# Unused products on TensorE in the first round of a fused audio-tower kernel

## What was changed

A new kind of step, `w`, is put into `PE_START` at 227 places; without the letters `w` the string is the old one. Each step is one float16 product of 128 x 504 into bank 2 of `pf`, between two experts, from weights that are already in SBUF; nothing reads its result. If experts were finished since the last such step, it first waits until VectorE has emptied the bank. The other engines, `PE_ROUND` and `PE_END` are unchanged.

```diff
-PE_START = ("qqqqqqqaaaaaaqaaqaaaaaaaaaaaaaaalaaaaaahhhhahaoqhoqhoohhohohhoohqhqooqoohalhooooaaaalalllaaaqqla"
-            "laalalalaalalalaallaalaallalallalaalahhlhlqalhhlooahhqlhoholohhlhooahqlolqllolhhlollllololholqll"
-            "hohhlhloo")
+PE_START = ("qqqqqwwwwwwwwwwwwwwwwwqwwwwwqwwwwwwwwwwwwwwwwwwwwwwwwwawwawwwawwwawwwawwwaqwwwawwwaqwwwwwawwwwwa"
+            "wwawawwwawwawwawwwwawwaawwwwwwwawwwawwwawwwwwaalawwwwwwwwwwwwwwwwwawwwwwaaaahhwwwwwhhahaoqhoqhw"
+            "oohhohohhoohqhqooqoohalhoowwwwwwooawwwwwwwwwawwwawwwalwawwwllwwwwlawwwwwwwwwawwwaqqlalwwawwawwww"
+            "lawlalaalalalawallawwwalaallawwwwwwlawwlwwwlawwlaawwlahhlhwwlqalhhlooahhqlhoholohhlhowwwwwwoahql"
+            "owwwwwwlqwlwlolhhlllollolowwlholqllhohhlhloo")
...
     in_order(start, {
+        "w": unused or repeat(None),
...
+            def unused():
+
+
+                evicted = 0
+                for i, part in enumerate(PE_START):
+                    if part != "w":
+                        continue
+                    experts = PE_START[:i].count("o") // CHUNKS0
+                    if experts > evicted:
+                        pe.wait_ge(F["gated"], n(experts))
+                        evicted = experts
+                    nc.tensor.matmul(pf[:, 2, 0:TOK], W("up1", 0, 128)[0], W("up1", 0, TOK)[0], start=True, stop=True)
+                    yield
```

More of the change, by code:

```diff
@@ L1 @@
 from contextlib import ExitStack, contextmanager
-from itertools import chain
+from itertools import chain, repeat
 import numpy as np
@@ L186 @@
            "loohlloohhhlollhlhhhlohoohhoohohohohhoohohhohohohhhhoooohohoohhohhohooooohoo")
-PE_START = ("qqqqqqqaaaaaaqaaqaaaaaaaaaaaaaaalaaaaaahhhhahaoqhoqhoohhohohhoohqhqooqoohalhooooaaaalalllaaaqqla"
-            "laalalalaalalalaallaalaallalallalaalahhlhlqalhhlooahhqlhoholohhlhooahqlolqllolhhlollllololholqll"
-            "hohhlhloo")
+PE_START = ("qqqqqwwwwwwwwwwwwwwwwwqwwwwwqwwwwwwwwwwwwwwwwwwwwwwwwwawwawwwawwwawwwawwwaqwwwawwwaqwwwwwawwwwwa"
+            "wwawawwwawwawwawwwwwawwaawwwwwwwawwwawwwawwwwwaalawwwwwwwwwwwwwwwwwawwwwwaaaahhwwwwwhhahaoqhoqhw"
+            "oohhohohhoohqhqooqoohalhoowwwwwwooawwwwwwwwwawwwawwwalwawwwllwwwwlawwwwwwwwwawwwaqqlalwwawwawwww"
+            "lawlalaalalalawallawwwalaallawwwwwwlawwlwwwlawwlaawwlahhlhwwlqalhhlooahhqlhoholohhlhowwwwwwoahql"
+            "owwwwwwlqwlwlolhhlollllolowwlholqllhohhlhloo")
 PE_ROUND = ("llhhoahhaohaolohallhooloqholahhoahoahoalhhalholahloalaolalhoalloalhallaqaolahlahlhaolahloolhhqll"
@@ L211, in in_order, with run_rounds @@
             next(parts[part])
-def run_rounds(queries_and_keys, first_attention, second_attention, hidden, output, orders):
+def run_rounds(queries_and_keys, first_attention, second_attention, hidden, output, orders, unused=None):
     start, middle, end = orders
@@ L1689, in output @@
                 last.then_inc(F["hid_used"], 1)
+            def unused():
[9 more added lines that the diff above has]
+                    yield
             run_rounds(softmax_queries_and_keys, softmax_attention, linear_and_causal_attention, hidden, output,
-                       (PE_START, PE_ROUND, PE_END))
+                       (PE_START, PE_ROUND, PE_END),
+                       unused=unused())
 def kernel(**inputs):
```

## What the kernel has to compute

```python
h = tok(x)                                # (64, 252, 128), batch norm over all rows
h = h + attn0(layernorm(h))               # softmax attention, 8 heads of 16, band added to the scores
h = h + ffn0(layernorm(h))                # 8 experts of 256, top 2 gated, gelu
h = h + attn1(layernorm(h))               # linear attention: cumulative sums of K^T V, 8 heads, values of 64
h = h + ffn1(layernorm(h))                # causal attention (2 heads of 64), its projection y, then 8 experts:
#   hid = gelu(y @ W1[e] + b1[e]);  eo = hid @ W2[e] + b2[e];  out = sum over e of eo * gate[e]
```

## The kernel as it stood

| | before |
|---|---|
| median of 3 runs | 4224.52 us (4214.78 to 4227.75) |
| profiled execution, its own time | 4218.9 us |
| its span | 4217.1 us |
| granted TensorE clock, mean | 0.982 |
| TensorE matmul busy | 4003.2 us (95%) |
| VectorE busy | 3258.5 us (77%) |
| ScalarE busy | 2768.8 us (66%) |
| GpSimd busy | 2532.9 us (60%) |

### Profiler output for the unedited kernel

How to read it: one execution, slowest core, us unless ns; L and a number is a source line. 1 busy time by engine, 2 the same in 40 slices (tenths; PEclk the granted TensorE clock), 3 DMA queues, 4 the chain that set the end, 5 groups by cost and what they waited for, 6 DMA issues and landing times.

```text
span 4217.1 us, 104773 instructions
## 1 busy us (share of the span) xinstructions
PE 4003.2 (95%) x41344; PEld 3007.8 (71%) x41344; DVE 3258.5 (77%) x8878; ACT 2768.8 (66%) x4796; POOL 2532.9 (60%) x2494
## 2 busy tenths in 40 slices
PE   7679999999999999999999999999999999999988
PEld 3346777777777777777777777777777777777766
DVE  3357788888887878888788888878888887887866
ACT  3235766667777666767676667666676767767654
POOL 2034666666666666666666666666666666666656
PEclk9779999999999999999999999999999999999999
DMA  4200000111100001110001011100101110010000
GB/s 153 70 28 28 19 21 26 29 31 31 31 24 24 19 29 31 31 31 27 23 16 31 29 31 31 31 19 16 31 29 31 31 31 19 16 31 29 29 16 6
DMA packets 136939, 127.62 MB, mean 30 GB/s; under 512 B 28928, under 2 KB 135360, under 8 KB 136448
## 3 DMA queue, kind: packets, MB, share of 16 engines
q1 hardware_dynamic: 136448, 120.91, 9.8%
HBM read 71.05 MB, written 49.55 MB: 29 GB/s over the span
## 4 chain that ended last, share of the span: by engine, by line
PE 78%; DVE 7%; ACT 7%; issue 3%; DMA 3%; SPq 1%; POOL 1%; ACTq 0%; DVEq 0%; POOLq 0%
PE pf L1301 14%; PE pf L1303 13%; PE pf L1302 13%; PE pa L1561 8%; PE pa L1301 4%; PE pa L1346 3%; PE pa L1303 3%; PE pa L1302 3%; PE pa L1447 3%; PE pa L1543 3%; PE pa L1409 2%; PE pa L1433 2%; PE pa L1641 2%; DVE h L1285 2%; ACT hid L886 2%
## 5 line engine op out<-in xcount | busy, mean ns | idle before, releaser
L660 POOL TENSOR_TENSOR hid_lo<-hid,hid_hi 128x504 f16<-128x504 f32 x1536 | 1793.2, 1177 | 1139.2 <-DVE hid_hi L1266 1139.1
L886 ACT ACTIVATE hid<-pf,vec 128x504 f32<-128x504 f32 x1536 | 1017.3, 679 | 470.9 <-PE pf L1303 378.3
L1301 PE MATMUL pf<-w_hi,hid_hi 128*126 128x128 f16 x6144 | 1131.3, 224 | 9.4 <-DVE h L1285 6.5
L1303 PE MATMUL pf<-w_hi,hid_lo 128*126 128x128 f16 x6144 | 1117.1, 221 | 0.0
L1302 PE MATMUL pf<-w_lo,hid_hi 128*126 128x128 f16 x6144 | 1116.7, 221 | 0.0
L1301 PEld LDWEIGHTS pf<-w_hi,hid_hi 128*126 128x126 f16 x6144 | 844.5, 137 | 135.9 <-DVE h L1285 59.7
L1302 PEld LDWEIGHTS pf<-w_lo,hid_hi 128*126 128x126 f16 x6144 | 845.8, 138 | 31.3
L1303 PEld LDWEIGHTS pf<-w_hi,hid_lo 128*126 128x126 f16 x6144 | 847.1, 138 | 0.0
L1266 DVE CAST hid_hi<-hid 128x504 f16<-128x504 f32 x1536 | 772.2, 521 | 35.5 <-ACT hid L886 26.8
L1285 DVE SCALAR_TENSOR_TENSOR h<-pf,gates,h 126x128 f32<-126x128 f32 x2048 | 572.6, 341 | 113.3 <-PE pf L1303 110.3
L1301 PE MATMUL pf<-xf_hi,w_hi 128*128 128x504 f16 x1536 | 581.6, 379 | 21.6 <-ACT hid L886 20.3
(11 more groups left out here) (208 smaller groups left out, 7402.8 us busy)
## 6 DMA issues: line engine op xcount, KB each, us to landing
qk_spread<-terms SPq DMA_DIRECT2D x224, 126.0 KB, 2.5
qk_spread<-terms SPq DMA_DIRECT2D x192, 63.0 KB, 2.3
y_scratch<-hid SPq DMA_DIRECT2D x32, 252.0 KB, 2.1
y_in<-y_scratch SPq DMA_DIRECT2D x32, 252.0 KB, 3.1
terms<-qk_hi SPq DMA_DIRECT2D x32, 252.0 KB, 2.4
terms<-qk_lo SPq DMA_DIRECT2D x32, 252.0 KB, 2.5
qk_spread<-terms SPq DMA_DIRECT2D x32, 252.0 KB
terms<-ot_hi SPq DMA_DIRECT2D x32, 252.0 KB, 2.4
```

Source lines behind the costliest of these rows:

```text
L660: nc.gpsimd.tensor_tensor(hid_lo[:, c % 8], hid[:, c % HIDS], hid_hi[:, c % 8], ALU.subtract).then_inc(hid_lo_done[c % 2], 1)
L886: nc.scalar.activation(hid[:, c % HIDS], pf[:, c % 2, 0:TOK], func, bias=vec[:, bias:bias + 1]).then_inc(F["hid_ready"], 1)
L1301: nc.tensor.matmul(out, ah, bh, start=start, stop=False, skip_group_check=skip)
L1303: return nc.tensor.matmul(out, al, bh, start=False, stop=stop, skip_group_check=skip)
```

## Timing with the edit

Run time stayed within half a per cent, down by 0.31%.

| | before | after |
|---|---|---|
| median | 4216.60 us (9 runs, 4213.10 to 4227.90) | 4205.63 us (9 runs, 4198.74 to 4213.93) |
| ratio, 95% interval | | 0.9969 (0.9956 to 0.9982) |
| profiled execution | 4218.9 us | 4198.74 us |
| its span | 4217.1 us | 4197.0 us |
| granted TensorE clock, mean | 0.982 | 0.996 |

By the ratio the kernel is 0.31% faster, 13 us (4216.60 x 0.0031); the forecast was 24 us. The profiled execution after is the fastest of its nine, so its span is 20 us shorter and not 13. The nine runs after had a mean granted clock of 0.992 to 0.996.

The account below looks back on a forecast made before the run. TensorE, busy 95% of the span, was taken to bound the kernel. 29 us of clock gain minus 5 us of price gave 24 us, from 4224.5 to about 4200 us, between 4178 and 4228 in 8 of 10 cases.

Parts of the forecast that it names:

- That the low clock follows the idle time: First round, 160 to 345 us: granted clock 0.52 to 0.66 around idle time, 0.97 where TensorE works closely.
- That the bursts might be too thin: First round: clock not raised, each product takes 0.42 us, 95 us against 56 us idle, ending near 4250 us; slower 0.13.
- 29 us of clock: First round, 160 to 345 us: gain from the raised clock, counted as three quarters of about 38 us.
- 5 us of price: First round: cost of products that end after the data was there or wait for the down products' bank.
- That most products fit the waits: First round: 227 products, about 48 us, against 56 us of idle time; above all the 47 before the first attention fit.
- The wait for the normalised input: Ahead of the first attention: 11.5 us of waiting, the longest 5.4, lies where the 47 products are put.
- ceiling of 38 us: First round, five stretches: busy time times the missing share of the clock, what a full clock would give at most.
- The most likely case named: Whole kernel: faster by over 0.3%, chance 0.67; within 0.3% had 0.2, slower 0.13.

## Review

### Why the prediction was right in its direction, and its gain nearly twice the measured one

**What makes the kernel faster.** TensorE waits much in the first round, and its granted clock then falls to the lower of its two levels, 1.2 GHz: 0.52 on average between 160 and 240 us. The 227 unused products raise it to 0.94 there and to 1.00 from 240 to 345 us, and the useful products run faster: over 180 us of the first round, the same 945 of them took 89 to 98 us of TensorE's time in place of 128. This is the main cause, and it was isolated: with the same steps and waits but products of 16 columns the clock was 0.55 again and the kernel took 1.0012 (1.0001 to 1.0024) of the time before, instead of 0.9969 (0.9956 to 0.9982). The Trainium skill, "TensorE: Matmul & The Clock Gate", Part 1 on the HAM clock gate, states that the slow level is the idle default and that activity releases it; by that rule the unused products raise the clock, and these traces agree (0.52 without them, 0.94 with them).

**That the low clock follows the idle time.** The prediction read this from stretches of 0.52 with waits beside a dense one of 0.97. It held, also in its detail that products are needed in each idle stretch: with the first 47 alone the clock was 0.86 up to 185 us and 0.52 from 185 to 240 us, and the time was 1.0006 (0.9996 to 1.0015) of before.

**That the bursts might be too thin.** This was the way named to the other side, with a time near 4250 us. It did not come with products of 504 columns; at 252 columns the clock between 185 and 240 us was 0.81 instead of 0.97, and the ratio 0.9981 (0.9972 to 0.9990). At 16 columns, where the clock was hardly raised, the products were short too, and the loss was 5 us; full products that run at the low clock throughout did not occur in any run, so this way stays untested. Its time was not added up either: 95 us of products against 56 us of idle time is 39 us more, which gives 4263 and not 4250 us.

**The sum, 29 us of clock minus 5 us of price: the price is the term that failed.** The forecast net gain was 24 us, the measured one is 13 (8 to 19 by its interval). The 5 us were to pay for all 227 products. The last 16 alone cost that much: with only them the kernel took 1.0013 (1.0003 to 1.0023) of the time before, 5.5 us, 0.34 us for each where the product itself takes 0.21. They stand where the expert work has become dense and the clock was 1.00 without them, so they bring nothing. The other 211 without these 16 gave a ratio of 0.9958 (0.9945 to 0.9971), 18 us, and 18 - 5.5 us is about the measured 13.

**That most products fit the waits.** Most did, but not nearly all. In the trace after, 200 of them lie in the 180 us of the kernel before that were just named. They take 43 to 51 us there, and TensorE's idle time shrank by 35 us, from 51.7 to 16.4. So 7 to 16 us lengthened the first round, beside the 5.5 us of the last 16. With each of the first 211 issued twice the idle time fell to 3.7 us and the second ones cost 24.2 of their 45 us: the waits were then nearly full. The wait for the normalised input went from 11.5 to 2.4 us, as forecast.

**The clock's term.** Its ceiling of 38 us was about right: the useful products of that stretch took 30 to 39 us less. How much of this would have turned into waiting for other engines, had the unused products not been there, no run shows, as none takes their price away and keeps their clock. So whether the 29 us were right, and how much of the 7 to 16 us is a true price, stays open. What is shown is the net: 22.7 us by the traces at the normalised input that starts at 348.11 us in the kernel before.

This figure compares single executions. Another kernel that is the same program up to that point was 4.2 us ahead of the kernel before there: between 272 and 324 us the same 299 products kept TensorE busy for 37.65 us in place of 42.09, at a clock of 0.79 in place of 0.70. Against that execution the lead is 18.5 us. The profiled execution after was the fastest of its nine. So the 18 us of the 211 and the 13 us of all rest on the timed runs, and the traces say where they come from, not how large they are to a few us.

**The range.** 4178 to 4228 us held the 4205.63 us. That the time came within 6 us of the forecast 4200 is partly luck: the kernel before itself came out at 4216.60 us over nine runs, where the forecast started from 4224.52 us over three. The most likely case named was a gain of over 0.3%; the measured 0.31% (0.18 to 0.44%) doesn't tell this from a smaller one.

### What to carry to other kernels

Where TensorE waits often in a start-up stage and its granted clock drops, unused products in the waits can pay, but each stretch needs its own: 211 of them gave 18 us here where the clock was low, and 16 more cost 5.5 us where it was already full. Place them only where the windows of the trace show a low clock. Price them by the idle time that is there: when they took 43 to 51 us, only 35 us of it were waits. To write a bank that another engine must first empty adds waits (TensorE waited 5.1 us for it in the dense stretch, where it waited 1.8 us before); whether another bank would have made the 16 cheaper was not tried. Before a low clock is priced from one profile, look at the same stretch in a second execution of the same program.

### What the runs showed of the hardware

The granted clock of a half-idle stretch differs between executions of the same instructions: over the same 299 products it was 0.70 in one and 0.79 in another, and the stretch took 52.48 and 48.20 us with the same waits.

A lead is not kept for certain. In the kernel without the last 16 products two transfers in a row took 4.16 and 3.96 us in one round, where the page of the kernel before has medians of 2.4 and 2.5 us; TensorE waited for such transfers twice, 3.8 us in all, and 5.2 us of a lead of 20.6 us were gone within two rounds. All eight traces have some such waits in their middle rounds, 4.3 to 10.4 us in all.
